# A mixture-of-experts layer with capacity: two of its eight experts computed for all tokens while the routing runs

### What does this kernel compute?

```python
x = x + _L1_ffn_ref(_layernorm(x), router_weight, ff_pre_act_weight, gate_weight, ff_post_act_weight)

def _L1_ffn_ref(x, router_weight, ff_pre_act_weight, gate_weight, ff_post_act_weight):
    NUM_EXPERTS = 8; TOPK = 2; CAP_FACTOR = 1.25; EPS = 1.1920929e-07     # DMODEL 128, DFF 512
    h = x.reshape(-1, 128); T = h.shape[0]                                  # T = 1024
    probs = softmax(h @ router_weight.T)
    topk_probs, selected = top_k(probs, TOPK)
    topk_probs = topk_probs / max(topk_probs.sum(-1), EPS)
    capacity = max(1, ceil(CAP_FACTOR * T * TOPK / NUM_EXPERTS))            # 320
    # pairs sorted by weight, largest first, then grouped by expert; slot = place within the expert
    keep = slot < capacity
    sw = where(keep, sw, 0.0)
    token_wsum = zeros(T).at[st].add(sw)
    kept_w = sw / max(token_wsum[st], EPS)
    expert_inputs = the kept tokens of each expert, [8, 320, 128]
    pre = einsum('ech,edh->ecd', expert_inputs, ff_pre_act_weight)
    gate = einsum('ech,edh->ecd', expert_inputs, gate_weight)
    expert_out = einsum('ecd,ehd->ech', pre * silu(gate), ff_post_act_weight)
    return the rows of expert_out, times kept_w, added at their tokens
```

### What does the change do?

Experts 6 and 7 of the second routed layer are no longer gathered. Each is computed for all 1024 tokens from xnt, its result is multiplied by the token's gate for that expert (zero where the token did not take it or was not kept) and added to x by VectorE between the products of experts 1 to 4. Experts 0 to 5 stay routed, so lists, gathers, scatters and the expert loop run over six.

- A dense unit is one of 4 chunks of the hidden width for one half of the tokens of one dense expert: 2 experts x 2 halves x 4 chunks = 16 units, each two float32 matmuls of 128x512 and, on ScalarE, a silu and (for the first 12) a copy out of PSUM. Each group of 4 units gives 16 result matmuls of 128x128.
- TensorE computes units 0 to 3 ahead of the transposes for the search, unit 4 behind them, one unit in each of the first seven search steps, results in and behind the last step, among the prefix sums and the lists, units 12 to 15 after the lists in place of idle work, and the last 16 result matmuls inside the first routed expert.
- GpSimd multiplies the products of units 0 to 11, each released by a step of VectorE's search; VectorE multiplies those of units 12 to 15, among the slot gates.
- The dense experts' weights are loaded first, into weight slots 2 and 3; routed experts 2 and 3 are loaded there afterwards.
- The nine loads of stage weights from stage 4 on become one with the load of the stage before them, with one semaphore.

The diff, cut to its core (the new semaphores are left out):

```diff
 L3F_PAIRS = 16 + 1
+DENSE = 2
 def perceiver(nc, xin, ctx_cols, ctx_rows, weights, rows, biases, l0f, l1f, l2f, l3f, cf, cb, ci, out):
...
         ctx_loaded = sem("ctx_loaded")
-        w_loaded = [sem(f"w_loaded{i}") for i in range(STAGES)]
+        w_loaded = [sem(f"w_loaded{i}") for i in range(3)]
+        w_loaded += [sem("w_loaded_rest")] * (STAGES - 3)
         half_set = sem("half_set")
...
+        def dense_silu(u):
+            return work[:, 512 * (u % 3):512 * (u % 3) + 512] if u % 3 < 2 else et[:, 0:512]
+        def dense_up(u):
+            return e[:, 512 * (u % 3):512 * (u % 3) + 512] if u % 3 < 2 else et[:, 512:1024]
+        def dense_hidden(g, c):
+            if g == 1:
+                return (q if c < 2 else at)[:, 512 * (c % 2):512 * (c % 2) + 512]
+            if g == 2:
+                a = 2048 * (c // 2) + 512 * (c % 2)
+                return big[:, a:a + 512]
+            return k[:, 512 * c:512 * c + 512]
+        def dense_y(d):
+            return xn[:, :, :].rearrange("p t d -> p (t d)") if d else work[:, 2944:3968]
+        def dense_bank(u):
+            return 2 if u % 2 else 6
+        def dense_unit(pe, u):
+            d, h, c = u // 8, u // 4 % 2, u % 4
+            if u % 8 == 0:
+                pe.wait_ge(rt_w[2 + d], 48)
+            if u >= 14:
+                pe.wait_ge(dn_h, u - 1)
+            elif u >= 2:
+                pe.wait_ge(dn_both, u - 1)
+            for part in range(2):
+                a = 512 * (1 - part) + 128 * c
+                last = mm(pe, bank(dense_bank(u) + part), slots[:, 2 + d, a:a + 128], xnt[:, 512 * h:512 * h + 512])
+            last.then_inc(dn_up, 1)
+        def dense_results(pe, g, first, n):
+            pe.wait_ge(dn_h, 4 * g + 4)
+            if g:
+                pe.wait_ge(dn_copied, g)
+            for i in range(first, first + n):
+                for c in range(4):
+                    a = 1024 + 128 * c
+                    last = mm(pe, bank(5)[:, 128 * i:128 * i + 128], dense_hidden(g, c)[:, 128 * i:128 * i + 128],
+                              slots[:, 2 + g // 2, a:a + 128], start=(c == 0), stop=(c == 3))
+            if first + n == 4:
+                last.then_inc(dn_y, 1)
+        def act_dense_unit(act, u):
+            act.wait_ge(dn_up, u + 1)
+            if u >= 3:
+                act.wait_ge(dn_h, u - 2)
+            last = act.activation(dense_silu(u), bank(dense_bank(u)), ACT.Silu)
+            if u < 12:
+                last = act.copy(dense_up(u), bank(dense_bank(u) + 1))
+            last.then_inc(dn_both, 1)
+        def act_dense_result(act, g):
+            act.wait_ge(dn_y, g + 1)
+            if g == 2:
+                act.wait_ge(rt_sent, 64)
+            a = 512 * (g % 2)
+            act.copy(dense_y(g // 2)[:, a:a + 512], bank(5)).then_inc(dn_copied, 1)
+        def pool_dense(pool):
+            for u in range(12):
+                pool.wait_ge(dn_both, u + 1)
+                if u == 2:
+                    pool.wait_ge(choice, 2)
+                elif u == 3:
+                    pool.wait_ge(weigh_turn, 1)
+                elif u:
+                    pool.wait_ge(dn_go, 1 if u == 1 else u - 2)
+                pool.tensor_tensor(dense_hidden(u // 4, u % 4), dense_silu(u), dense_up(u), ALU.mult).then_inc(dn_h, 1)
+        def dve_dense_product(dve, u):
+            dve.wait_ge(dn_both, u + 1)
+            if u == 12:
+                dve.wait_ge(dn_h, 12)
+                dve.wait_ge(dn_y, 1)
+            dve.tensor_tensor(dense_hidden(u // 4, u % 4), dense_silu(u), bank(dense_bank(u) + 1), ALU.mult).then_inc(dn_h, 1)
...
-            def __init__(self, n, src, capacity, slot, gated):
+            def __init__(self, n, src, capacity, slot, gated, experts):
                 self.n, self.src, self.capacity, self.slot, self.gated = n, src, capacity, slot, gated
+                self.experts = experts
                 self.slots = 8 * capacity
...
                 self.pairs = capacity % 128 != 0
-                self.blocks = self.slots // 128
+                self.blocks = experts * capacity // 128
+                self.list_bank = 4 if gated else 5
                 self.rows = nc.dram_tensor(f"rows{n}", (2 * N + self.slots, D), F32).ap()
...
-        r0 = Routed(0, l0f, L0_CAPACITY, L0F_SLOT, False)
-        r1 = Routed(1, l1f, L1_CAPACITY, L1F_SLOT, True)
+        r0 = Routed(0, l0f, L0_CAPACITY, L0F_SLOT, False, 8)
+        r1 = Routed(1, l1f, L1_CAPACITY, L1F_SLOT, True, 8 - DENSE)
         zeros_set = sem("zeros_set")
...
             def load(e, s):
...
-            for s in range(4):
+            if r.gated:
+                for d in range(DENSE):
+                    load(r.experts + d, 2 + d)
+            for s in range(4 - DENSE if r.gated else 4):
                 load(s, s)
...
-            for e in range(4):
+            if r.gated:
+                for d in range(DENSE):
+                    sp.wait_ge(dn_y, 2 * d + 2)
+                    load(2 + d, 2 + d)
+            for e in range(r.experts - 4):
                 sp.wait_ge(rt_y, 8 * n + e + 1)
...
             for s in range(4):
-                sp.wait_ge(rt_made[s], stored(r, s, 2))
+                sp.wait_ge(rt_made[s], stored(r, s, 2 if s + 4 < r.experts else 1))
             for g in range(4):
...
                 gather(e)
-            for e in range(8):
-                if e < 4:
+            for e in range(r.experts):
+                if e + 4 < r.experts:
                     gather(e + 4)
...
         def pe_lists(pe, r):
-            pe_idle_work(pe, 8, at=0)
+            if not r.gated:
+                pe_idle_work(pe, 8, at=0)
             for h in range(2):
...
                 for c in range(T * h, T * h + T):
-                    last = pe.matmul(bank(5)[:, 0:2 * r.blocks], lane_hot[:, c, :], block_hot[:, c, 0:2 * r.blocks],
+                    last = pe.matmul(bank(r.list_bank)[:, 0:2 * r.blocks], lane_hot[:, c, :], block_hot[:, c, 0:2 * r.blocks],
                                      start=(c == 0), stop=(c == 2 * T - 1))
                 if h == 0:
-                    pe_idle_work(pe, 4, at=0)
+                    if r.gated:
+                        dense_results(pe, 2, 2, 2)
+                    else:
+                        pe_idle_work(pe, 4, at=0)
             last.then_inc(rt_list, 1)
-            pe_idle_work(pe, 4, at=0)
+            if not r.gated:
+                pe_idle_work(pe, 4, at=0)
         def pe_slot_gates(pe, r):
...
             for c in range(2 * T):
-                last = pe.matmul(bank(5)[:, 0:3 * r.blocks], lane_hot[:, c, :], gate_hot[:, c, 0:3 * r.blocks],
+                last = pe.matmul(bank(r.list_bank)[:, 0:3 * r.blocks], lane_hot[:, c, :], gate_hot[:, c, 0:3 * r.blocks],
                                  start=(c == 0), stop=(c == 2 * T - 1))
...
             def y(e):
...
                 pe.wait_ge(rt_h, 32 * n + 4 * (e + 1))
+                if e == 1 and r.gated:
+                    pe.wait_ge(dn_copied, 2 * DENSE)
                 if e == 1:
...
             if r.gated:
-                pe_idle_work(pe, 14, at=0)
+                for u in range(12, 16):
+                    dense_unit(pe, u)
+                pe.wait_ge(dn_h, 15)
             turn(0)
-            for e in range(8):
+            for e in range(r.experts):
                 s = e % 4
-                pe.wait_ge(rt_w[s], 32 * n + 16 * (e // 4 + 1))
+                pe.wait_ge(rt_w[s], 32 * n + 16 * (e // 4 + 1 + (r.gated and 4 - DENSE <= e < 4)))
                 pe.wait_ge(rt_cols, 8 * n + e + 1)
...
                     if r.gated:
+                        if e == 0 and c == 1:
+                            pe.wait_ge(dn_h, 16)
                         waitfrom(pe, rt_h, 32 * n, 4 * e + c - 1)
...
                             pe_slot_gates(pe, r)
-                        if e < 7:
+                            if r.gated:
+                                dense_results(pe, 3, 0, 4)
+                        if e + 1 < r.experts:
                             turn(e + 1)
-            y(7)
-            pe.wait_ge(rt_rows, 8 * (n + 1))
+            y(r.experts - 1)
+            pe.wait_ge(rt_rows, 8 * n + r.experts)
             pe_keys(pe, n + 1, 3 * n + 3)
         def act_routed(act, r):
...
             columns(0)
-            for e in range(8):
+            for e in range(r.experts):
                 s = e % 4
                 for c in range(4):
+                    if r.gated and e == 0 and c == 0:
+                        act.wait_ge(dn_h, 16)
                     act.wait_ge(rt_up, 32 * n + 4 * e + c + 1)
...
                                        bias=slots[:, s, 1024 + c:1025 + c]).then_inc(rt_h, 1)
-                    if c == 1 and e < 7:
+                    if c == 1 and e == 0 and r.gated:
+                        act_dense_result(act, 3)
+                    if c == 1 and e + 1 < r.experts:
                         columns(e + 1)
...
             dve.wait_ge(rt_list, 2 * r.n + 1)
```

(69 more changed lines are left out.)

### What did one profiled run look like?

How to read it: one execution, slowest core, us unless ns; L and a number is a source line. 1 busy time by engine, 2 the same in 40 slices (tenths; PEclk the granted TensorE clock), 3 DMA queues, 4 the chain that set the end, 5 groups by cost and what they waited for, 6 DMA issues and landing times.

```text
span 972.1 us, 18344 instructions
## 1 busy us (share of the span) xinstructions
PE 809.2 (83%) x6735; PEld 516.9 (53%) x6751; DVE 645.8 (66%) x1761; ACT 332.3 (34%) x872; POOL 264.9 (27%) x352
## 2 busy tenths in 40 slices
PE   5875977569787248996899899999997998988997
PEld 3533953245545115764466466666664665744764
DVE  3686137978887672334887877777776886876544
ACT  3100526937034002222274222222226853822021
POOL 2011735752630005521173000000004753710000
PEclk9997997979999559998989999999999998999999
DMA  9512420000001302301001011111102000000200
GB/s 364 216 50 90 139 71 1 2 2 1 2 1 76 98 0 74 136 23 52 1 2 35 25 33 40 39 34 40 37 11 66 3 4 1 3 1 1 66 9 22
DMA packets 26222, 45.47 MB, mean 47 GB/s; under 512 B 3617, under 2 KB 20897, under 8 KB 25121
## 3 DMA queue, kind: packets, MB, share of 16 engines
q1 hardware_dynamic: 23840, 39.72, 12.2%
q0 software_dynamic: 2304, 4.72, 1.6%
HBM read 34.99 MB, written 9.44 MB: 46 GB/s over the span
## 4 chain that ended last, share of the span: by engine, by line
PE 61%; DVE 18%; POOL 5%; issue 4%; ACT 4%; DVEq 3%; DMA 3%; SPq 1%; ACTq 0%; POOLq 0%
PE ps L312 54%; PE ps L1426 2%; POOL work L1265 2%; PE ps L1625 2%; DMA rsb<-in_rows 1%; DVE stats L256 1%; PE ps L284 1%; POOL big L1252 1%; PE ps L296 1%; POOL rstd L278 1%; DVE e L2153 1%; DVE work L1554 1%; DVE et L2006 1%; SPq L827 1%; DVE moments L259 1%
## 5 line engine op out<-in xcount | busy, mean ns | idle before, releaser
L312 PE MATMUL ps<-xnt,slots 128*128 128x512 f32 x424 | 200.0, 599 | 2.1 <-DVE et L2397 1.0
L312 PEld LDWEIGHTS ps<-slots,big 128*128 128x128 f32 (+1 forms) x1168 | 149.0, 190 | 57.3 <-issue 38.0
L312 PE MATMUL ps<-slots,big 128*128 128x128 f32 (+1 forms) x1168 | 153.6, 278 | 8.6 <-DVE big L2279 5.2
L278 POOL TENSOR_TENSOR rstd<-variance,minus_half 128x4 f32<-128x4 f32 x28 | 28.7, 1026 | 367.3 <-DVE variance L265 359.5
L312 PEld LDWEIGHTS ps<-xnt,slots 128*128 128x128 f32 x424 | 73.3, 192 | 63.0 <-issue 58.1
L284 PE MATMUL ps<-cbs 128*128 128x512 bf16 (+1 forms) x274 | 76.8, 406 | 29.0 <-DVEq L1093 12.2
L2088 ACT ACTIVATE work<-ps 128x512 f32<-128x512 f32 x72 | 42.9, 597 | 148.2 <-PE ps L312 148.2
L1119 DVE SCALAR_TENSOR_TENSOR x<-ps,gcol,x 128x128 f32<-128x128 f32 x288 | 81.0, 343 | 6.6
L2279 DVE TENSOR_TENSOR big<-work,ps 128x512 f32<-128x512 f32 x72 | 49.5, 687 | 47.4 <-ACT work L2088 47.0
L312 PE MATMUL ps<-big,work 64*128 64x128 f32 (+2 forms) x320 | 54.8, 436 | 15.0 <-DVE et L2006 4.5
L284 PEld LDWEIGHTS ps<-cbs 128*128 128x128 bf16 x290 | 29.9, 112 | 65.2 <-DVE variance L265 13.6
(11 more groups left out here) (351 smaller groups left out, 1465.1 us busy)
## 6 DMA issues: line engine op xcount, KB each, us to landing
slots<-in_l2f SPq DMA_DIRECT2D x36, 192.0 KB, 2.3
slots<-in_l1f SPq DMA_DIRECT2D x8, 768.0 KB, 5.1
slots<-in_l0f SPq DMA_DIRECT2D x8, 514.0 KB, 4.1
slots<-in_l3f SPq DMA_DIRECT2D x17, 192.0 KB, 2.4
made<-slots SPq DMA_DIRECT2D x2, 1024.0 KB, 16.1
rows<-xn SPq DMA_DIRECT2D x4, 512.0 KB, 6.4
et<-made SPq DMA_DIRECT2D x16, 128.0 KB, 2.6
cfs<-in_cf SPq DMA_DIRECT2D x1, 1801.0 KB, 9.2
```

The source lines that it names most:

```text
L278: pool.tensor_tensor(rstd[:, 4 * h:4 * h + 4], variance[:, 4 * h:4 * h + 4], minus_half[:, 4 * h:4 * h + 4], ALU.pow).then_inc(rstd_ready, 1)
L312: return pe.matmul(o, lhs, rhs, start=start, stop=stop)
```

### How fast was the old version?

| | |
|---|---|
| median of 3 runs | 975.44 us (973.46 to 976.89) |
| the profiled execution | 973.93 us, span 972.1 us |
| mean granted clock of TensorE | 0.933 |
| busy: TensorE matmul | 809.2 us (83%) |
| busy: TensorE weight load | 516.9 us (53%) |
| busy: VectorE | 645.8 us (66%) |
| busy: ScalarE | 332.3 us (34%) |
| busy: GpSimd | 264.9 us (27%) |
| chain that ended last | PE 61%, DVE 18%, POOL 5%, issue 4%, ACT 4% |
| the layer's logits end on TensorE | at 318.4 us |
| TensorE's transposes for the search begin | at 326.23 us |
| the eight steps of the search | 328.34 to 347.88 us |
| lists complete on TensorE | at 361.4 us |
| transposes of the first gathered rows begin | at 368.47 us |
| the last scatter has landed | at 442.1 us |

### What did the forecast say?

The prediction took VectorE's capacity search to bound the routing and TensorE the expert loop. Its terms, -16 + 2 + 1 + 1 + 4 - 1 + 0.5 = -8.5 us, gave 967 us, 962 to 973 in 8 of 10 cases.

### What happened to the run time?

The kernel now needs 1.2% less time.

The changed kernel took 964.61 us (median of 4 runs, 959.7 to 967.1) against 975.51 us before; the ratio is 0.9884, 95% interval 0.9839 to 0.9929, 10.9 us less. The profiled execution took 963.27 us, span 961.4 us, mean granted clock 0.945 (before 972.1 us and 0.933).

A forecast was written before the change was run, and what follows sets the result against it.

The forecast's parts named there:

- the prediction's own estimate: On TensorE: the added 32 matmuls of 128x512 and 64 of 128x128 take 30 + 17 = 47 us.
- Two experts less: In the second routed layer's TensorE-bound expert loop: two experts leave the chain, -16.0 us.
- The added load brings the clock up by itself: In the capacity search: the added TensorE load raises the granted clock from 0.50, so steps get no longer.
- The prediction's other way: Through the routing: clock stays at 0.50, units take twice their time, 987 us; slower was given 0.07.
- A unit hides in a search step, if the clock is high: In the search steps: one unit, 1.9 us at most, fits where TensorE works 0.20 of 2.46 us.
- +10 us for the steps at half the clock: In the search steps, if the clock stays at 0.50: units taking twice their time add 10 us.
- Four units ahead of the search: Ahead of the search, from 318.4 us: four units, partly at the low clock, end after 326.23 us, +2 us.
- faster transposes: On TensorE: the faster clock shortens transposes and small matmuls, -1 us.
- Results queued around the lists: Around the lists: queued result matmuls delay the chain, +1 us.
- Units 12 to 15 behind the lists: Before the first expert: these units and their products end after the gathered rows land at 368.47 us, +1 us.
- The last 16 result matmuls inside the first expert: Inside the first routed expert: 16 result matmuls at 0.26 us each reach the chain, +4 us.
- Products and additions: GpSimd's products beside VectorE's scans, and eight additions for each dense expert: +0.5 us.

### Why was the prediction right?

**The main cause.** Two experts left a loop that TensorE bounds, where two of them take 15.97 us, and most of the work that replaced them went into a stretch in which TensorE had been nearly idle behind VectorE's search. With the two experts left out and nothing in their place the kernel took 958.06 us against 975.92 us before; with the dense work added, 964.61 us. So some 50 us of TensorE work (the prediction's own estimate from the rows of before was 47 us) cost 6.5 us by the medians of four executions each, which lie up to 10.7 us apart, and 4.5 us by the trace.

**Two experts less, forecast -16.0 us.** Right. With the two experts left out and nothing in their place, the stretch from the transposes of expert 2's rows to the first of the last scatters took 39.78 instead of 55.75 us, 15.97 us less. The changed kernel has that scatter 11.46 us earlier, which leaves 4.51 us for the dense work.

**The added load brings the clock up by itself.** Right. The first dense units began at a granted clock of 0.50 (318 to 321 us), had 0.68 from 321 to 324 us and 1.00 from 325 us on, under uninterrupted matmuls. The Trainium skill, page "TensorE: Matmul & The Clock Gate", section "What's actually happening", has the engine at 1.2 GHz when idle or cold and at 2.4 GHz once warm; the trace agrees in both levels. The prediction's other way, a clock that stays at 0.50 through the routing and 987 us, did not come about.

**A unit hides in a search step, if the clock is high.** Right but for the first step, which took 2.74 us. The others stayed 2.46 us long, with 0.4 to 0.7 us of TensorE idle left in each. With the matmuls of each step's unit doubled, steps took 3.55 us and the kernel 971.81 us: 7.2 us more for seven steps. The prediction had +10 us for the steps at half the clock, which no run had.

**Four units ahead of the search, forecast +2 us, and faster transposes, -1 us.** The net +1 was right in sign and too large: the first scan came 0.36 us later. The units ran until 327.69 us, 1.46 us after the old start of the transposes for the search, and the transposes took 0.89 instead of 1.98 us. The prediction saw only TensorE there. VectorE's own result was late as well: a GpSimd product from 323.26 to 324.56 us held up two VectorE operations, 1.43 us instead of 0.36 us. Both delays overlap, so they cost once.

**Results queued around the lists, forecast +1 us.** Near: from the first scan to the first gather the delay grew by 0.86 us. Of this 0.28 us came in the first search step, beside a GpSimd product. The rest came at the lists: VectorE's last operand was ready at 361.50 us, 0.63 us later than before, and the list matmuls, which before followed their operand by 0.04 us, stood behind eight result matmuls until 362.40 us.

**Units 12 to 15 behind the lists, forecast +1 us.** Mis-sized: 0.0 us. The first gather went out 1.22 us late and the first gathered rows were transposed 1.23 us late. The rows landed as the units ended, so the units fitted the gather's wait, with nothing to spare.

**The last 16 result matmuls inside the first expert, forecast +4 us.** Mis-sized, and the largest miss of the sum: the stretch from the first transposes of gathered rows to those of expert 2 grew by 2.22 us, from 13.05 to 15.27 us. The prediction charged all 16 x 0.26 us to the chain, though TensorE had idle time there before, while VectorE made the slot gates and the first product. This is the window in the kernel before (length, then busy of PE, PEld, DVE, ACT and POOL):

```profile
372.50:375.00 2.50, 1.42 (x7) 0.90 (x6) 1.41 (x5) 0.42 (x2) 1.89 (x3) 1.00 0.22 52
```

In the changed kernel the results took 3.66 us there, of which this idle time covers 1.08 us. That they took it up first is read from the traces, not tested by a run.

**Products and additions, forecast +0.5 us.** Mis-sized: the additions to x alone cost 1.06 us. From the transposes of expert 2 to the first of the last scatters the changed kernel took 40.84 us, and the kernel with six experts and no dense work 39.78 us. The chain of the changed kernel shows the addition (`x`) between two of VectorE's products (`big`), and TensorE goes on only after the second:

```profile
395.10 0.49 DVE big L1205
395.59 0.26 DVE x L1210
395.85 0.36 DVE e L1190 x2
...
396.77 0.50 DVE big L1205
...
397.32 4.15 PE ps L314 x28
```

**The sum.** The forecast was -8.5 us and 967 us. The terms measured -16.0 + 1.2 + 2.2 + 1.1 = -11.5 us up to the scatter, 3.0 us more gain than forecast: the charges for the last results (1.8 us), units 12 to 15 (1.0), the start of the search (0.6) and the lists (0.1) were too high, and the one for the additions 0.6 too low. The rest of the program, which the change leaves as it was, lost 0.8 us of this in the profiled execution. In it the window of 20 us from 841 us had a granted clock of 0.83 where the kernel before had 1.00 in the same work, and a stretch of 17.1 us took 20.4 us; other stretches were shorter. Medians differ by 10.9 us, so the forecast was 2.4 us too cautious. The mechanism was right; that the time came so near with terms off by up to 1.8 us is in part luck.

**Where the gain does not come from.** Not from the high clock in the search: with idle matmuls there in place of dense units, and eight experts routed, the granted clock was 1.00 and the kernel took 975.91 us against 975.92 us, and the first gathered rows were transposed 0.27 us later than before, counted from the logits. Not from the pacing of GpSimd's products: without it the kernel took 964.34 us.

**What stays open.** Whether the units behind the lists also pay by holding the clock up through the gather's wait. With idle matmuls as the load and eight experts TensorE was idle for 2.03 us there, with six experts and no dense work for 3.12 us; in both profiled executions the granted clock then fell to 0.50 in the first expert, which cost 1.7 and 2.7 us. In the kernel before, after 1.84 us of idle time, it did not fall, and in the three kernels with dense units it stayed at 1.00. These are single executions, and no run isolates it. So the equal times with the idle matmuls may hide a gain of up to 1.7 us, and the 6.5 us between the medians may be less than the dense work costs. Neither the merged load of the stage weights nor another number of dense experts was tried by itself; the start of the stage, at 308.7 us, moved by 0.06 us, so the merged load had moved next to nothing by then.

### What carries over to other kernels?

When one engine bounds a loop and is idle in the stretch before it, compute part of the loop's work there even if it is much more work in total: here 35 us of added 128x512 matmuls and their results took the place of two experts, and the kernel became 11 us shorter, because only 4.5 us of them reached the chain: 1.2 us ahead of the first gather, 2.2 us for the results inside the first expert and 1.1 us for the additions. Size each piece by the step it must hide in (here 2.0 us in a step of 2.46 us) at the clock it will get, and charge work inside the loop only for what exceeds the idle time already there. Look at small operations added to the second engine of a tight loop: 16 additions of 0.35 us cost 1.06 us.

### What did the runs show of the hardware?

A GpSimd `tensor_tensor` of 128x512 with its operands in SBUF held up some of the VectorE operations beside it that work in SBUF. Pairs of 128x64 took 1.43 and 1.20 us instead of 0.36 and 0.29 us, and an addition of one integer per row 0.72 instead of 0.15 us; each ended within 0.15 us of the GpSimd operation. A 128x1024 copy took 1.60 instead of 0.69 us and ended 0.56 us behind it. Not all were held: a `tensor_scalar` and a copy of one element per row kept their 0.22 us (at 330.08 us) and 0.15 us (at 327.25 us) beside a product. VectorE's scan of 1024 elements out of PSUM, with accumulation, kept 1.28 us beside every product. It goes the other way too: the GpSimd product issued at 326.69 us, just after the 128x1024 copy had begun, took 1.77 instead of 1.27 us. The addition of the first search step, the held product and a product beside a scan:

```profile
330.21 0.72 DVE L2304 CUSTOM_DVE_ANT_0 trial<-found,cis 128x2 uint16<-128x2 uint16 x1
...
326.69 1.77 POOL L814 TENSOR_TENSOR k<-work,e 128x512 f32<-128x512 f32 x1 [2.12 <-DVE picks L2289]
...
338.86 1.26 POOL L814 TENSOR_TENSOR at<-work,e 128x512 f32<-128x512 f32 x1 [1.20 <-DVE trial L2310]
```

The Trainium skill, page "SBUF — State Buffer", section "Who interferes with whom", says that a VectorE operation with two SBUF inputs, or a copy in a two-port mode, and a GpSimd operation block each other for a whole instruction, and that the one issued first wins. The traces agree: 1.43 us for the held pair against 0.36 us, and 1.77 us for the held product against 1.27 us.
